# First scan: delta is summed in PSUM by three VectorE operations, with GpSimd waiting beside some of them

### What is the reference?

```python
dt = jnp.einsum('brl,dr->bdl', dt_low, dt_proj_w)
dt = jax.nn.softplus(dt + dt_proj_b[None, :, None])   # delta
...
dA = jnp.exp(d[..., None] * A)
state = state * dA + (d * u)[..., None] * b[:, None, :]
y = jnp.einsum('bdn,bn->bd', state, c)
```

### What was edited?

The two operations on VectorE that formed t and e - t are gone from the scan. ScalarE now writes 1 + e into a tile of its own (a new pass), and takes its logarithm into the place of du. VectorE then forms the correction in a free place of du*B in PSUM, with one operation on two SBUF operands, and sums delta there by two more with one operand in PSUM. GpSimd's step product waits until the first of these, or du, is done, at steps 23 to 26. The remainder in the split of B and C also moves from SBUF to the free place in PSUM.

```diff
@@ -406,6 +407,19 @@
         own = self.acc[:, h * HC:(h + 1) * HC, :]
         self.nc.scalar.activation(own, own, ACT.Exp, scale=-1.0).then_inc(self.e_rdy, 1)
 
+    def act_u1(self, act, b, h):
+
+        act.wait_ge(self.e_rdy, 2 * b + h + 1)
+        own = slice(h * HC, (h + 1) * HC)
+        self.nc.scalar.activation(self.tmp[:, own, :], self.acc[:, own, :], ACT.Identity, bias=1.0).then_inc(self.u1_rdy, 1)
+
+    def act_ln_u1(self, act, b, h):
+        act.wait_ge(self.u1_rdy, 2 * b + h + 1)
+        if b >= self.dbl:
+            act.wait_ge(self.bu_done, 1 + (b - self.dbl + 1) * STEPS)
+        own = slice(h * HC, (h + 1) * HC)
+        self.nc.scalar.activation(self.du[:, b % self.dbl, own, :], self.tmp[:, own, :], ACT.Ln).then_inc(self.ln_rdy, 1)
+
     def act_ln(self, act, b, h):
         act.wait_ge(self.q_rdy, 2 * b + h + 1)
         own = self.tmp[:, h * HC:(h + 1) * HC, :]
@@ -468,9 +482,13 @@
                 out=acc[:, c, t:L], in0=self.conv_in(b, c)[:, 0:L - t], scalar=cw[:, c, DC - 1 - t:DC - t],
                 in1=acc[:, c, t:L], op0=ALU.mult, op1=ALU.add).then_inc(self.conv_v, 1)
 
-    def dve_split(self, dve, b):
+    def dve_split(self, dve, b, s=None):
 
         V, q, part, rest, ps = self.nc.vector, 5 * b, self.bc3[:, b % self.dbl, :], self.low[64:96, :], self.bank_x()
+        if self.alone:
+            rest = self.free_place(s)[64:96, 0, :]
+        if s is not None:
+            dve.wait_ge(self.scan_done, s + 1 + self.ring)
         dve.wait_ge(self.xp_rdy, b + 1)
         V.tensor_copy(part, ps[0:96, :]).then_inc(self.bc_split, 1)
         dve.wait_ge(self.bc_split, q + 1)
@@ -480,6 +498,8 @@
         V.tensor_copy(part[64:96, :], rest).then_inc(self.bc_split, 1)
         dve.wait_ge(self.bc_split, q + 4)
         V.tensor_tensor(part[64:96, :], rest, part[64:96, :], ALU.subtract).then_inc(self.bc_split, 1)
+        if self.alone:
+            dve.wait_ge(self.bc_split, q + 5)
 
     def dve_t(self, dve, b, h):
 
@@ -497,6 +517,28 @@
         dve.wait_ge(self.d_step, n + 1)
         dve.wait_ge(self.ln_rdy, 2 * b + h + 1)
         V.tensor_tensor(D_, D_, self.tmp[:, own, :], ALU.add).then_inc(self.d_step, 1)
+
+    def free_place(self, s):
+
+        return self.bu[:, (s or 0) % self.nbu, :, :]
+
+    def dve_softplus(self, dve, b, h, s):
+
+
+        V, own, n, at = self.nc.vector, slice(h * HC, (h + 1) * HC), self.d_count(b, h), self.free_place(s)
+        D_ = self.dlt[:, b % self.dbl, own, :]
+        if s is not None:
+            dve.wait_ge(self.scan_done, s + 1 + self.ring)
+        dve.wait_ge(self.u1_rdy, 2 * b + h + 1)
+        V.scalar_tensor_tensor(out=at, in0=self.tmp[:, own, :], scalar=1.0, in1=self.acc[:, own, :],
+                               op0=ALU.subtract, op1=ALU.subtract).then_inc(self.q_rdy, 1)
+        dve.wait_ge(self.q_rdy, 2 * b + h + 1)
+        V.tensor_tensor(at, D_, at, ALU.subtract).then_inc(self.d_step, 1)
+        dve.wait_ge(self.d_step, n + 1)
+        dve.wait_ge(self.ln_rdy, 2 * b + h + 1)
+        V.tensor_tensor(D_, at, self.du[:, b % self.dbl, own, :], ALU.add).then_inc(self.d_step, 1)
+
+        dve.wait_ge(self.d_step, n + 2)
 
     def dve_du(self, dve, b, h):
         V, own = self.nc.vector, slice(h * HC, (h + 1) * HC)
@@ -735,9 +777,10 @@
                         S.act_z(act, b, (at - 13) // 2)
                     if at in (16, 20):
                         S.act_e(act, b, (at - 16) // 4)
+                        S.act_u1(act, b, (at - 16) // 4)
                     if at == 22:
                         for h in range(2):
-                            S.act_ln(act, b, h)
+                            S.act_ln_u1(act, b, h)
 
                 def exp(s):
                     b, half, n, _ = place(s)
@@ -790,15 +833,13 @@
 
             @block.vector
             def _(dve):
-                def prologue(b, at):
+                def prologue(b, at, s=None):
                     if at in (1, 3, 5, 7):
                         S.dve_conv(dve, b, at // 2)
                     if at == 11:
-                        S.dve_split(dve, b)
-                    if at in (18, 21):
-                        S.dve_t(dve, b, (at - 18) // 3)
+                        S.dve_split(dve, b, s)
                     if at in (23, 25):
-                        S.dve_delta(dve, b, (at - 23) // 2)
+                        S.dve_softplus(dve, b, (at - 23) // 2, s)
                     if at in (24, 26):
                         S.dve_du(dve, b, (at - 24) // 2)
 
@@ -818,7 +859,7 @@
                         product(s + 1)
                     S.dve_scan(dve, s, s % R)
                     if b + 1 < B:
-                        prologue(b + 1, at)
+                        prologue(b + 1, at, s)
                 nc.vector.memset(eps[:], EPS).then_inc(eps_rdy, 1)
                 dve.wait_ge(x_in, 16)
                 for i in range(TT):
@@ -847,6 +888,11 @@
                     low(chunk(-1, at))
                 for s in range(NST):
                     b, _, _, at = place(s)
+
+                    if b + 1 < B and at in (23, 25):
+                        pool.wait_ge(S.q_rdy, 2 * (b + 1) + (at - 23) // 2 + 1)
+                    if b + 1 < B and at in (24, 26):
+                        pool.wait_ge(S.d_step, S.d_count(b + 1, (at - 24) // 2) + 3)
                     S.pool_step(pool, s, s % R)
                     if chunk(b, at) is not None:
                         low(chunk(b, at))
```

More of the change, by code:

```diff
@@ L239, in __init__ @@
         self.q_rdy = m.sem("q_rdy")
+        self.u1_rdy = m.sem("u1_rdy")
         self.ln_rdy = m.sem("ln_rdy")
```

### Where does the old version spend its time?

How to read it: one execution, slowest core, us unless ns; L and a number is a source line. 1 busy time by engine, 2 the same in 40 slices (tenths; PEclk the granted TensorE clock), 3 DMA queues, 4 the chain that set the end, 5 groups by cost and what they waited for, 6 DMA issues and landing times. The chain is left out here.

```text
span 2052.9 us, 26750 instructions
## 1 busy us (share of the span) xinstructions
PE 1609.3 (78%) x8322; PEld 913.7 (45%) x8322; DVE 1720.8 (84%) x2176; ACT 1185.4 (58%) x1828; POOL 1324.2 (65%) x637
## 2 busy tenths in 40 slices
PE   4575764865664978888888899999989998167888
PEld 1222221322222745666566655666656664133444
DVE  2999999999998667999699958888568886878886
ACT  5686776776753346656666555444464454256675
POOL 2589889888993003997199917888338886754120
PEclk8687988988997789999999999999999999579999
DMA  6646646546645632433334245455535742732000
GB/s 198 239 155 222 225 158 209 172 169 203 196 123 160 265 113 91 147 108 114 113 107 121 101 176 180 156 191 181 190 122 190 246 127 84 234 101 83 30 22 26
DMA packets 129716, 310.35 MB, mean 151 GB/s; under 512 B 23825, under 2 KB 33169, under 8 KB 124465
## 3 DMA queue, kind: packets, MB, share of 16 engines
q1 hardware_dynamic: 86496, 208.37, 29.8%
q10 hardware_dynamic: 31232, 60.17, 8.4%
q0 software_dynamic: 11856, 40.12, 6.7%
HBM read 217.12 MB, written 91.49 MB: 150 GB/s over the span
## 5 line engine op out<-in xcount | busy, mean ns | idle before, releaser
L558 POOL TENSOR_TENSOR ssm_hs<-ssm_hs,ssm_Cs 128x1024 f32<-128x1024 f32 x128 | 314.1, 2465 | 89.8 <-DVE ssm_hs L525 89.8
L558 POOL TENSOR_TENSOR moe_hs<-moe_hs,moe_Cs 128x1024 f32<-128x1024 f32 x128 | 301.6, 2356 | 46.3 <-DVE moe_hs L525 45.4
L525 DVE TENSOR_TENSOR_SCAN moe_hs<-moe_dA,moe_bu 128x1024 f32<-128x1024 f32 x128 | 292.6, 2286 | 21.3 <-ACT moe_dA L438 12.9
L548 POOL TENSOR_TENSOR moe_U<-moe_U,moe_hs 128x1024 f32<-128x1024 f32 x128 | 302.6, 2364 | 6.5
L1624 PE MATMUL moe_pgu<-all_Wreg,moe_xt 128*128 x1896 | 301.0, 312 | 0.0
L525 DVE TENSOR_TENSOR_SCAN ssm_hs<-ssm_dA,ssm_bu 128x1024 f32<-128x1024 f32 x128 | 291.7, 2280 | 0.1
L353 PE MATMUL ssm_pY<-ssm_hs,ssm_ident 128*128 128x512 f32 x512 | 276.8, 668 | 6.0 <-POOL ssm_hs L558 5.9
L1574 PE MATMUL moe_pgu<-all_Wreg 128*128 128x256 f16 x2112 | 253.3, 278 | 20.6 <-DVE moe_hsl L1821 17.9
L1574 PEld LDWEIGHTS moe_pgu<-all_Wreg 128*128 128x128 f16 x2112 | 209.6, 100 | 67.1 <-DVE moe_hsl L1821 17.1
L1624 PEld LDWEIGHTS moe_pgu<-all_Wreg,moe_xt 128*128 128x128 f16 x1896 | 185.4, 98 | 92.5
L842 POOL TENSOR_TENSOR ssm_wlo<-ssm_wst,ssm_whi 128x1360 f16<-128x1360 f32 (+2 forms) x63 | 188.4, 2991 | 35.4 <-ACT ssm_wst L759 35.4
(11 more groups left out here) (290 smaller groups left out, 3205.4 us busy)
## 6 DMA issues: line engine op xcount, KB each, us to landing
ssm_wst<-in_w_all SPq DMA_DIRECT2D x51, 680.0 KB, 5.3
y_d<-moe_yo ACTq DMA_DIRECT2D x79, 256.0 KB, 3.4
all_Wreg<-w_hi SPq DMA_DIRECT2D x16, 1088.0 KB, 5.8
all_Wreg<-w_lo SPq DMA_DIRECT2D x16, 1088.0 KB, 8.9
w_hi<-ssm_whi SPq DMA_DIRECT2D x51, 340.0 KB, 2.3
w_lo<-ssm_wlo SPq DMA_DIRECT2D x51, 340.0 KB, 3.1
ssm_Cs<-c_d SPq DMA_DIRECT2D x64, 256.0 KB, 5.4
moe_Cs<-c_d ACTq DMA_DIRECT2D x64, 256.0 KB, 4.0
```

What stands on the lines that cost most here:

```text
L525: self.nc.vector.tensor_tensor_scan(self.hs[:, j, :, :].rearrange("p k t -> p (k t)"), self.dA[:, q, :, :].rearrange("p k t -> p (k t)"), ...
L548: self.nc.gpsimd.tensor_tensor(Y, Y, self.hs[:, j, :, :], ALU.add).then_inc(self.acc_done, 1)
L558: self.nc.gpsimd.tensor_tensor(self.hs[:, j, :, :], self.hs[:, j, :, :], self.Cs[:, i:i + 1, :].to_broadcast([P, HC, L]), ALU.mult)\
```

### How fast was the old version?

| | before |
|---|---|
| time, median of 3 runs | 2055.48 us (2053.53 to 2060.76) |
| the profiled execution's own time | 2055.38 us |
| its span in the trace | 2052.9 us |
| VectorE busy in the span | 1720.8 us (84%) |
| ScalarE busy | 1185.4 us (58%) |
| GpSimd busy | 1324.2 us (65%) |
| TensorE matmul busy | 1609.3 us (78%) |

### Faster or slower?

Run time went down by 1.7%.

The changed kernel takes 2021.83 us (median of 4 runs, 2019.95 to 2029.49), the kernel before 2056.82 us (4 runs, 2053.53 to 2060.76). The ratio is 0.9827, 95% interval 0.9807 to 0.9847: 31 to 40 us faster. The profiled span fell from 2052.9 to 2017.8 us, by 35.1.

A forecast was written before the change was run, and what follows sets the result against it. The prediction took VectorE to bound the first scan. Three batches saving 27 to 36 us, perhaps 2 from the first, less 3, were summed to about 29.5 us off 2056.82, giving 2026 us, range 2013 to 2042.

The forecast's parts named there:

- What bounds: First scan: VectorE sets the pace, busy 97.87 of 100 us, so time taken off it comes off the end.
- The saving of a half: Per half batch on VectorE: 8.8 us go, 3.7 to 5.2 come in their place, saving 3.6 to 5.1 us.
- The split: Last piece of the split, on VectorE: falls from 2518 ns to about 0.7, saving 1.8 us a batch.
- The first batch: Preparation ahead of the scan loop, in a chain through ScalarE that gains a pass: gives perhaps 2 us.
- The cost against: GpSimd held four times a batch, some 1.2 us each, and crowding weight pieces reach VectorE as waits: 3 us off.
- The sum: Whole kernel: 27 to 36 us from three batches, perhaps 2 from the first, less 3: about 29.5 us saved.

### Why was the prediction nearly right, and where it missed?

**What bounds.** The prediction said that VectorE sets the pace of the first scan, so that its savings come off the end. Right: the scan loop, from the first scan operation's start to the last one's, fell from 556.0 to 522.6 us, by 33.4. VectorE's busy time in it fell by 33.5 us, and its idle time stayed at 14.4 and 14.5.

**The main cause.** In these traces an operation of VectorE with two SBUF operands that starts while a GpSimd instruction runs waits for that instruction's end; one with an operand in PSUM doesn't. In the kernel after, all eight operations that started so ended 1.08 or 1.09 us behind GpSimd's end, however long GpSimd still had to run. Before, a half batch had five operations from SBUF alone, 11.49 us together, with two of them at 3.25 us; after, it has two, and two at 1.22 to 1.23 us with an operand in PSUM, 6.83 us together. With delta's sum put back from PSUM into SBUF and nothing else changed, the last of the three operations went from 1.22 to 3.25 us, the loop grew by 14.7 us, and the kernel took 2038.2 us instead of 2021.8. With the remainder of the split of B and C alone put back, the split's last piece went from 0.69 to 3.13 us, the loop grew by 7.1 us, and the kernel took 2031.6 us. With GpSimd's waits alone taken out the loop grew by 3.1 us and the kernel took 2026.6 us, with an interval that overlaps the whole change's. So the two places in PSUM hold some 21.8 of the 33.4 us, if they add up. The other 11.6 weren't tested apart: they are left to the operation that is gone (the tensor_scalar alone had cost 1.82 us a half, 10.9 in six) and to the waits.

**The saving of a half.** Predicted 3.6 to 5.1 us, measured 4.66. The reason given, that most of the old operations' time was waiting, held: the four take 0.69 and three times 1.22 us ahead of the loop, 4.4 us, so 5.9 of their 10.30 us in the loop was waiting. But two terms of the saving were off and nearly cancelled, which is luck. The four operations cost 10.30 us, not 8.8, because the group means had mixed in two halves that run ahead of the loop beside an idle GpSimd. And du, left out of the sum as if it stayed the same, went from 1.19 to 1.96 us. The new three came to 4.88 us, inside the 3.7 to 5.2 given.

**The split.** Predicted 1.8 us a batch, measured 2.7. The last piece gave 2.4, as its price was the same kind of mixed mean (2518 ns over four, 3130 in the loop); the cast to bf16 ahead of it, which the prediction left out, gave 0.24.

**The first batch.** This is the step whose sign was wrong: "gives perhaps 2". The prediction expected the first batch's preparation, which runs ahead of the loop, to gain some 2 us. Instead the first scan operation started at 65.9 us instead of 63.3, 2.6 later. The timeline of before, at the end of that preparation:

```profile
49.87 1.06 ACT L407 ACTIVATE ssm_acc<-ssm_acc 128x1024 f32<-128x1024 f32 x1
50.95 1.28 ACT L412 ACT_TABLE_LOAD   x1
...
52.24 2.00 ACT L412 ACTIVATE ssm_tmp<-ssm_tmp 128x1024 f32<-128x1024 f32 x2
...
54.09 1.23 DVE L499 TENSOR_TENSOR ssm_dlt<-ssm_dlt,ssm_tmp 128x1024 f32<-128x1024 f32 x1
```

and of after:

```profile
50.73 1.06 ACT L408 ACTIVATE ssm_acc<-ssm_acc 128x1024 f32<-128x1024 f32 x1
51.82 1.06 ACT L414 ACTIVATE ssm_tmp<-ssm_acc 128x1024 f32<-128x1024 f32 x1
52.89 1.28 ACT L421 ACT_TABLE_LOAD   x1
54.19 2.00 ACT L421 ACTIVATE ssm_du<-ssm_tmp 128x1024 f32<-128x1024 f32 x2
55.35 1.22 DVE L539 TENSOR_TENSOR ssm_dlt<-ssm_bu,ssm_du 128x1024 f32<-128x1024 f32 x1 [4.35 <-ACT ssm_du L421]
...
57.82 1.23 DVE L533 SCALAR_TENSOR_TENSOR ssm_bu<-ssm_tmp,ssm_acc 128x1024 f32<-128x1024 f32 x1
```

The chain there goes through ScalarE. The new pass of 1.06 us stands in it twice, once in each half, so the logarithm starts 1.95 us later. VectorE, which has no busy GpSimd beside it to be spared from, sits 4.35 us for it and adds it 1.26 us later than before (55.35 against 54.09). The other half of the delay is VectorE's own order: the second half's three operations now all stand behind the first half's addition (from 57.82), where before two of the second half's four had run ahead of it. So one operation more follows the logarithm, about 1.3 us. This is read from the trace; it wasn't tried alone.

**The cost against.** The prediction took 3 us off for GpSimd's waits and late pieces reaching VectorE as idle time. No idle time came. GpSimd was held less than assumed: it sat idle 5.5 us for these waits in all three batches, where four a batch at 1.2 us make 14. A cost of another kind did come: GpSimd's weight pieces, shifted in time, met du, and 0.76 us in six halves make 4.6 us. It could have been more: two of the six du started 0.03 and 0.71 us behind a piece and took 3.81 and 3.13 us, three others started 0.03 to 0.12 us ahead of one and took 1.20.

**The sum.** 29.5 us predicted, 35.0 measured between the medians. The prediction's own terms make 30.5, not 29.5: the middle of its 27 to 36, and 2, less 3. By the trace the first scan ends 30.8 us earlier (33.4 less 2.6). The other 4 us of the span lie behind it, where the change did nothing, 3 of them between the layers: from the end of the last scan operation of the first layer to the first of the second the six traced kernels took between 176 and 182 us, with no order by what was changed, and this kernel of before took the longest. That spread is larger than the 4 us, so they aren't put down to the change; its cause stays open. Also, the savings of the six halves (28) and of the split (8) make 36 us and the loop only 33.4. Neighbouring operations on VectorE overlap a little at their ends in the trace, 16.3 us in the loop before and 14.1 after, which makes up most of the difference.

### What carries over to other kernels?

Where VectorE and GpSimd work side by side and VectorE sets the pace, look for VectorE operations from SBUF alone whose mean lies well above that of an operation of the same shape with a PSUM operand. Here, with such an operand, they kept their 1.22 to 1.23 us beside GpSimd's products and pieces, and a place in PSUM that is free for a step was enough. A wait on GpSimd ahead of an operation guards that one and can send the collision on to the next: with waits alone added to the kernel before, two additions fell from 3.25 to 1.23 us, du rose from 1.19 to 3.00, and the kernel gained only 10 to 17 us. Before a mean is used as a price, see whether it mixes stretches with and without the neighbour; a group of eight with two at 1.2 us hid three quarters at 3.25.

### What did the runs show of the hardware?

Whichever of the two engines starts first isn't delayed, and 0.03 us can decide it. In the kernel after, du at 169.04 us started 0.03 us ahead of a weight piece on GpSimd, and at 305.60 us 0.03 us behind one:

```profile
169.04 1.20 DVE L546 TENSOR_TENSOR ssm_du<-ssm_dlt,ssm_U 128x1024 f32<-128x1024 f32 x1
169.07 3.79 POOL L883 TENSOR_TENSOR ssm_wlo<-ssm_wst,ssm_whi 128x1360 f16<-128x1360 f32 x1 [1.41 <-ACT ssm_wst L802]
...
305.57 2.77 POOL L883 TENSOR_TENSOR ssm_wlo<-ssm_wst,ssm_whi 128x1360 f16<-128x1360 f32 x1 [1.34 <-ACT ssm_wst L802]
305.60 3.81 DVE L546 TENSOR_TENSOR ssm_du<-ssm_dlt,ssm_U 128x1024 f32<-128x1024 f32 x1
```

Ahead, du takes 1.20 us and the piece 3.79; behind, du takes 3.81 and the piece 2.77. The one that comes second waits for nearly the whole of the other, and the wait is counted in its duration. The Trainium skill (SBUF — State Buffer, section "SBUF: two separate sides") calls the port pair that VectorE and GpSimd share "an exclusive lock, not a bandwidth split", held by the first comer for the whole instruction, when VectorE's operation has two SBUF inputs and GpSimd's reads SBUF, as both do here. These rows agree with it in both directions.

The tensor_scalar of before has a single SBUF input, and it met the same fate: 0.69 us ahead of the loop, 1816 ns in the mean within it. That section names operations in a two-port mode beside those with two inputs; the trace shows the wait, not the mode.
